# A four-layer chain on one core: the last layer's downward filters as eight 64x32 tiles, with a new order of the side work

### What does this kernel compute?

```python
# L0: attention over the rows of each channel map
Q, K, V = conv1x1(x, Wq), conv1x1(x, Wk), conv1x1(x, Wv)       # 128 channels each
y = softmax(Q @ K.T) @ V                                        # 32x32 per channel
x = batchnorm(conv1x1(y, Wr)) + x
# L1: 8 heads of 32 channels, attention over 1024 pixels
q, k, v = split(w_qkv @ group_norm(x))
x = x + w_proj @ (softmax((q*s).T @ (k*s)) @ v) + b_proj
# L2: linear attention
xn = group_norm(x);  k, v = split(kv_w @ xn + kv_b)
out = (softmax(k, pixels) @ v.T) applied to softmax(k, channels)
x = xn + out_w @ gelu(group_norm(out)) + out_b
# L3: filtered leaky ReLU
x = x + bias
x = fir_up(x, axis=W); x = fir_up(x, axis=H)                    # 32x32 -> 64x64, 12 taps
x = leaky_relu(x, 0.2) * sqrt(2)
x = fir_down(x, axis=W); x = fir_down(x, axis=H)                # 64x64 -> 32x32, 12 taps
```

### What does the change do?

The two products of each downward filter with 128-row weights become eight products with 64-row, 32-column weights. `hd` has two items for each ct instead of four and `wd` one instead of two; each item fills banks 6 and 7 (row half g goes to bank g). The number of products in the program rises from 8 to 16 for each ct's `hd` and from 4 to 8 for its `wd`, each over 512 columns as before.

To match, a second upward matrix `up_w` is loaded and scaled once, `wu`'s columns come out in another order, `hu`'s items are numbered so that one needs only one half of `wu`'s result, the turn into `d1` is two of 512 columns for each `hd` item with a stride of 16 elements instead of 32, and the turn into `o3` reads runs of 16 elements from the two banks in alternation.

The tables `SIDE`, `BANK`, `TAIL`, `TAIL_BANK` and the list in `bank_free` are replaced as a whole. In the new order the first items of a period stand in slot 0 (before: 1); `copy_x` is in slot 8 (before: 10), `l0qa` in 18 (before: 13); corr0, corr1, av0 and av1 are in slots 21, 21, 22 and 23 (before: 21, 21, 25, 27).

```diff
 SIDE = {
-    1: ["q1a"], 2: ["q1b"], 3: ["proj0a", "proj0b", "proj1a"], 5: ["stats2a", "proj1b", "stats2b", "k1a", "k1b"],
...
-    16: ["l0ka", "kmax1"], 17: ["rmax1", "l0kb", "kmaxT"], 18: ["kmaxS"], 19: ["flipq", "flipk", "l0va", "l0vb"],
-    20: ["flipv"], 21: ["corr0", "qe1", "corr1", "ksub0", "soft0a", "soft0b", "ksub1", "kexp0", "soft1", "kexp1"],
-    22: ["qn0", "ctx0a", "ctx0b"], 24: ["soft2a"], 25: ["soft2b", "av0"], 26: ["qn1"], 27: ["av1", "y0a", "y0b"],
...
-    45: ["wu00"], 46: ["wu01"], 47: ["hu00", "rows3"], 48: ["hu01"], 49: ["hu02", "zt1"],
-    50: ["hu03"], 51: ["hd00a", "hd00b"], 52: ["hd01a"], 53: ["hd01b"], 54: ["wd0a", "wd0b"],
-    55: ["wu10"], 56: ["wu11"], 57: ["hu10"], 58: ["hu11"], 59: ["hd10a"], 60: ["hu12"],
-    61: ["turn4", "hu13", "rows4"], 62: ["hd10b", "hd11a", "hd11b"], 63: ["wd1a", "wd1b"],
+    0: ["q1a", "proj0a"], 1: ["proj0b"], 2: ["proj1a"], 3: ["stats2a", "q1b"], 4: ["proj1b"],
...
+    19: ["kmax0", "l0qb", "qe0", "rmax1", "l0ka", "l0kb", "flipq"], 20: ["l0va", "flipk", "kmax1", "l0vb"],
+    21: ["kmaxT", "corr0", "corr1", "flipv", "soft0a", "soft0b", "soft1", "qe1"],
+    22: ["soft2a", "kmaxS", "ksub0", "av0", "kexp0", "ksub1", "soft2b", "y0a", "kexp1"],
+    23: ["qn0", "qn1", "av1", "ctx0a", "y0b"], 24: ["ctx0b"], 25: ["rows1", "y0t", "ctx1a", "ctx1b"], 26: ["qT0a"],
...
+    41: ["z0a", "z0b"], 43: ["z1a"], 44: ["zt0", "z1b"], 45: ["turn3"], 46: ["wu00", "hu00"], 47: ["wu01"],
+    48: ["hu01"], 49: ["hu02", "zt1"], 50: ["hu03"], 51: ["hd00"], 52: ["wu10"], 53: ["rows3", "wu11"], 54: ["hu10"],
+    55: ["hd01"], 56: ["hu11"], 57: ["wd0"], 58: ["hu12"], 59: ["hd10"], 60: ["hu13"], 61: ["turn4", "hd11"],
+    62: ["rows4"], 63: ["wd1"],
 }
...
+            def short_turned(i, ct, p):
...
+                dve.wait_ge(hd_mm.sem, hd_mm(i, 2 * ct + p + 1))
+                for g in range(2):
+                    dve.transpose(d1[:, p, g * HALF:(g + 1) * HALF].rearrange("p (h c) -> p c h", h=H),
+                                  ps[:, bank_of(f"hd{ct}{p}", i) + g, :].rearrange("p (c w) -> p c w", w=W))\
+                        .then_inc(d1_ok.sem, 1)
...
             def tall(i, ct, q):
 
-                if q == 0:
-                    pe.wait_ge(u1_ok.sem, u1_ok(i, 2 * ct + 2))
...
+                p, half = q // 2, q % 2
+                if p == 0:
+                    pe.wait_ge(u1_ok.sem, u1_ok(i, 2 * ct + half + 1))
...
-            def short(i, ct, half, p):
-
-                pe.wait_ge(u2_in.sem, u2_in(i, 4 * ct + 2 * half + p + 1))
-                for g in range(2):
-                    ins = pe.matmul(ps[64 * g:64 * g + 64, bank_of(f"hd{ct}{half}{'ab'[p]}", i), :], dn_m[:, :],
-                                    u2[:, half, p, g, :], start=True, stop=True)
+            def short(i, ct, p):
+
+                pe.wait_ge(u2_in.sem, u2_in(i, 4 * ct + 2 * p + 2))
+                for j in range(4):
+                    for g in range(2):
+                        rows = slice(64 * g, 64 * g + 64)
+                        ins = pe.matmul(ps[32 * j:32 * j + 32, bank_of(f"hd{ct}{p}", i) + g, :], dn_m[rows, :],
+                                        u2[rows, p, j // 2, j % 2, :], start=True, stop=True)
                 ins.then_inc(hd_mm.sem, 1)
...
+                for cb in range(4):
+                    for half in range(2):
+                        rows = slice(64 * half, 64 * half + 64)
+                        ins = pe.matmul(ps[32 * cb:32 * cb + 32, bank_of(f"wd{ct}", i) + half, :], dn_m[rows, :],
+                                        d1[rows, cb // 2, (cb % 2) * HALF:(cb % 2 + 1) * HALF], start=True, stop=True)
```

More of the change, by code:

```diff
@@ L337, in chain_kernel @@
                  (wv1, weights["wv1"]), (wp1, weights["wp1"]), (wkv2, weights["wkv2"]), (wo2, weights["wo2"]),
[L338 to L339 removed]
+                 (avg16, consts["avg16"]), (up_w, filters["up_w"]), (up_m, filters["up_m"]), (dn_m, filters["dn_m"])]
+        PREP_V = 6
         PREP_P = 5
@@ L1249, in bank_free @@
                         pe.wait_ge(row_ok.sem, row_ok(b, 2))
-                elif name == "l0qa":
-                    if b is None:
-                        pass
-                    elif b is not None and i is None:
-                        pe.wait_ge(v1_ok.sem, v1_ok(b, 4))
-                    else:
-                        pe.wait_ge(kv_ok.sem, kv_ok(i, 10))
                 elif name == "kv6":
@@ L1264, in bank_free @@
                         pe.wait_ge(gn_v[1].sem, gn_v[1](i, 6))
-                    elif b is not None and j is None:
-                        pe.wait_ge(kv_ok.sem, kv_ok(i, 10))
-                    else:
-                        pe.wait_ge(l0_sb.sem, l0_sb(j, 1))
-                elif name == "l0qb":
+                    else:
+                        pe.wait_ge(kv_ok.sem, kv_ok(i, 12))
+                elif name == "v1b":
+                    if i is None:
+                        pe.wait_ge(v1_ok.sem, v1_ok(b, 3))
+                    else:
+                        pe.wait_ge(kv_ok.sem, kv_ok(i, 14))
+                elif name == "l0qa":
                     if b is None:
@@ L1290, in bank_free @@
                     else:
-                        pe.wait_ge(l0_sb.sem, l0_sb(j, 3))
+                        pe.wait_ge(l0_sb.sem, l0_sb(j, 5))
+                elif name == "corr0":
+                    pe.wait_ge(l0_sb.sem, l0_sb(j, 6))
+                elif name == "corr1":
+                    if b is None:
+                        pe.wait_ge(l0_sb.sem, l0_sb(j, 5))
+                    elif b is not None and i is None:
+                        pe.wait_ge(l0_sb.sem, l0_sb(j, 5))
+                    else:
+                        pe.wait_ge(cmc_ok.sem, cmc_ok(i, 1))
                 elif name == "kmaxS":
@@ L1331, in bank_free @@
                     else:
-                        pe.wait_ge(ctx_ok.sem, ctx_ok(i, 1))
+                        pe.wait_ge(cmb_ok.sem, cmb_ok(i, 1))
+                elif name == "ctx0a":
+                    if b is None:
+                        pe.wait_ge(kv_ok.sem, kv_ok(i, 6))
+                    elif b is not None and j is None:
+                        pe.wait_ge(cmc_ok.sem, cmc_ok(i, 1))
+                    else:
+                        pe.wait_ge(y0_ok.sem, y0_ok(j, 1))
                 elif name == "ctx1a":
@@ L1408, in bank_free @@
                         pe.wait_ge(res0.sem, res0(j, 4))
+                elif name == "norm1a":
+                    if b is None:
+                        pe.wait_ge(res0.sem, res0(j, 3))
+                    elif b is not None and i is None:
+                        pe.wait_ge(res0.sem, res0(j, 3))
+                    else:
+                        pe.wait_ge(o2_ok.sem, o2_ok(i, 1))
                 elif name == "o21a":
@@ L1412, in bank_free @@
                     else:
+                        pe.wait_ge(o2_ok.sem, o2_ok(i, 2))
+                elif name == "o21b":
+                    if b is None:
+                        pe.wait_ge(ctx_ok.sem, ctx_ok(i, 2))
+                    elif b is not None and j is None:
                         pe.wait_ge(o2_ok.sem, o2_ok(i, 1))
-                elif name == "norm1a":
+                    else:
+                        pe.wait_ge(gn_v[0].sem, gn_v[0](j, 7))
+                elif name == "q0a":
                     if b is None:
@@ L1732, in wide @@
                     rows = slice(64 * p, 64 * p + 64)
-                    ins = pe.matmul(ps[:, bank_of(f"wu{ct}{half}", i) + p, :], up_m[rows, :], t1[rows, ct, half * HALF:(half + 1) * HALF],
+                    ins = pe.matmul(ps[:, bank_of(f"wu{ct}{half}", i) + p, :], up_w[rows, :], t1[rows, ct, half * HALF:(half + 1) * HALF],
                                     start=True, stop=True)
@@ L1744, in tall @@
+                for a in range(2):
+                    rows = slice(64 * a, 64 * a + 64)
+                    ins = pe.matmul(ps[:, bank_of(f"hu{ct}{q}", i) + a, :], up_m[rows, :], u1[rows, half, p * HALF:(p + 1) * HALF],
                                     start=True, stop=True)
                 ins.then_inc(hu_mm.sem, 1)
-            def short(i, ct, half, p):
-                pe.wait_ge(u2_in.sem, u2_in(i, 4 * ct + 2 * half + p + 1))
-                for g in range(2):
-                    ins = pe.matmul(ps[64 * g:64 * g + 64, bank_of(f"hd{ct}{half}{'ab'[p]}", i), :], dn_m[:, :],
-                                    u2[:, half, p, g, :], start=True, stop=True)
-                ins.then_inc(hd_mm.sem, 1)
@@ L1899 @@
     wide = toeplitz(a[L3 + "up_filter"], 2 * np.arange(W)[:, None] - np.arange(UPH)[None] + 6)
-    arrays["up_m"] = np.zeros((2, 2, W, 2, UPH), np.float32)
-    arrays["up_m"][:, 0, :, 0] = arrays["up_m"][:, 1, :, 1] = wide
-    arrays["up_m"] = arrays["up_m"].reshape(P, P)
-    arrays["dn_m"] = np.zeros((2, UPH, 2, W), np.float32)
+    up = np.zeros((2, 2, W, 2, 2, W), np.float32)
+    for g in range(2):
+        up[:, g, :, g] = wide.reshape(W, 2, W)
+    arrays["up_m"] = up.reshape(P, P)
```

(4 more changed lines are left out.)

320 lines of the change are left out of this document (119 added, 201 removed), and 34 rows, old and new, of tables (BANK, SIDE, TAIL, TAIL_BANK).

### What did one profiled run look like?

The page is one execution under the profiler, slowest core; times in us unless marked ns, Lnnn a source line. Parts: engine busy times, 40 slices in busy tenths (PEclk is TensorE's granted clock), DMA queues, the critical chain, the costliest instruction groups (busy, mean ns, idle before and its releaser), DMA issues.

```text
span 3769.7 us, 60230 instructions
## 1 busy us (share of the span) xinstructions
PE 3572.7 (95%) x22401; PEld 1773.8 (47%) x22401; DVE 2739.3 (73%) x4891; ACT 2968.4 (79%) x6992; POOL 41.4 (1%) x57
## 2 busy tenths in 40 slices
PE   6999999999999999999999999999999999999987
PEld 3445545354453545545354454545545354454423
DVE  5667778677777877778677787867778677787645
ACT  2888888888788887888878788887878878788852
POOL 0000000000000000000000000000000000000000
PEclk7889999999999999999999999999999999999998
DMA  2212120121211112120121211112120121211000
GB/s 78 60 40 63 41 71 7 51 60 40 73 38 37 44 43 68 40 71 12 48 58 46 68 38 46 34 44 67 41 72 13 48 56 46 68 38 48 21 17 12
DMA packets 75523, 175.79 MB, mean 47 GB/s; under 512 B 16352, under 2 KB 19040, under 8 KB 73184
## 3 DMA queue, kind: packets, MB, share of 16 engines
q1 hardware_dynamic: 74512, 170.69, 16.6%
q10 hardware_dynamic: 720, 1.26, 0.1%
HBM read 36.62 MB, written 17.30 MB: 14 GB/s over the span
## 4 chain that ended last, share of the span: by engine, by line
PE 80%; ACT 10%; DVE 6%; issue 3%; DMA 0%; SPq 0%; ACTq 0%; POOL 0%; DVEq 0%; POOLq 0%
PE ps L1081 30%; PE ps L1150 12%; PE ps L1109 11%; PE ps L1129 10%; ACT ps L963 5%; PE ps L1701 3%; PE ps L1751 3%; ACT u L1027 2%; ACT prob L954 2%; PE ps L1733 2%; PE ps L1636 2%; PE ps L1648 2%; PE ps L1760 2%; DVE mxh L665 1%; PE ps L1743 1%
## 5 line engine op out<-in xcount | busy, mean ns | idle before, releaser
L665 DVE TENSOR_REDUCE mxh<-ps 128x1 f32<-128x512 f32 x2048 | 1306.9, 679 | 297.9 <-PE ps L1129 291.4
L963 ACT ACTIVATE ps<-ps,mxh 128x512 f32<-128x512 f32 x2048 | 1371.1, 679 | 155.0 <-DVE mxh L665 132.4
L954 ACT ACTIVATE prob<-ps 128x512 f32<-128x512 f32 x2048 | 1124.7, 613 | 316.9 <-PE ps L1109 309.8
L1109 PE MATMUL ps<-qs,ks 97*128 97x512 f32 x2048 | 880.7, 507 | 10.6 <-ACT prob L954 10.5
L1129 PE MATMUL ps<-ks,qs 96*128 96x512 f32 x2048 | 690.6, 413 | 23.9 <-ACT ps L963 15.7
L1109 PEld LDWEIGHTS ps<-qs,ks 97*128 97x128 f32 x2048 | 348.6, 192 | 560.2 <-issue 297.5
L1150 PE MATMUL ps<-prob,vo 128*32 128x512 f32 x4096 | 566.2, 626 | 0.2 <-ACT prob L954 0.2
L1129 PEld LDWEIGHTS ps<-ks,qs 96*128 96x128 f32 x2048 | 396.1, 194 | 166.2 <-ACT ps L963 61.5
L963 ACT ACTIVATION_READ_ACCUMULATOR ps<-ps,mxh 128x1 f32 x2048 | 454.3, 222 | 0.0
L1081 PE MATMUL ps<-xn,wqk 128*128 128x512 f32 x512 | 246.2, 614 | 13.3 <-DVE lo L648 9.3
L1081 PE MATMUL ps<-wkv,xn 128*128 128x512 f32 x512 | 245.0, 608 | 3.7 <-DVE xn L592 3.7
(11 more groups left out here) (120 smaller groups left out, 3434.2 us busy)
## 6 DMA issues: line engine op xcount, KB each, us to landing
qs<-hi SPq DMA_DIRECT2D x256, 128.0 KB, 2.4
ks<-hi SPq DMA_DIRECT2D x252, 128.0 KB, 2.3
xb<-in_x SPq DMA_DIRECT2D x32, 512.0 KB, 4.4
qs<-lo SPq DMA_DIRECT2D x128, 128.0 KB, 2.4
xa<-xb SPq DMA_DIRECT2D x16, 1024.0 KB, 4.7
recs<-recd SPq DMA_DIRECT2D x64, 256.0 KB
out<-xn SPq DMA_DIRECT2D x32, 512.0 KB, 2.6
ks<-lo SPq DMA_DIRECT2D x126, 128.0 KB, 2.3
```

What stands on the lines that cost most here:

```text
L665: dve.tensor_reduce(mxh[:, k, e:e + 1], ps[:, max_bank(b, at), :], AX_X, ALU.max, negate=True).then_inc(max_ok.sem, 1)
L954: act.activation(prob[:, n % 2, h, :], ps[:, k % 2, :], ACT.Exp).then_inc(p_ok.sem, 1)
L963: act.activation(ps[:, bank, :], ps[:, bank, :], ACT.Exp, bias=mxh[:, k, e:e + 1], accum_out=sumh[:, m // NT % 2, k, e:e + 1]).then_inc(su ...
L1109: pe.matmul(ps[:, k % 2, :], ks[0:STACK + 1, (u // 2) * Q4 + h, s * P:(s + 1) * P], qs[0:STACK + 1, u, h, :], start=True, stop=True).then_ ...
```

### How long did it take before?

| what | us |
|---|---|
| median of 3 runs | 3770.84 |
| the profiled execution | 3771.88 |
| its span, first to last instruction | 3769.7 |
| TensorE busy | 3572.7 (95%) |
| VectorE busy | 2739.3 (73%) |
| ScalarE busy | 2968.4 (79%) |

### Faster or slower?

The edit saved 1.3% of the run time.

The changed kernel takes **3717.59 us** (median of 4 runs, 3707.65 to 3725.55) beside 3767.82 for the kernel before on the same chip: ratio 0.9865, 95% interval 0.9836 to 0.9893, so 50 us or 1.3% faster. The forecast was 3711 (60 us faster) with a range of 3670 to 3762.

What follows compares the result with a forecast made beforehand. A period was taken as bound by what TensorE issues, the filter slots nearly by ScalarE too. Terms -4.4 - 0.5 + 0.5 + 0.5 = -3.9 us, 14 times -55, sixteenth period -3, tail -2: 3711 us, range 3670 to 3762.

Steps and rivals of the forecast that it cites:

- The item, 1.06 (1.00 to 1.20): TensorE's price in us for one eight-tile hd or wd item, with its ends; six items an image.
- Rival B: An item's tiles don't run side by side on TensorE: 1.9 us an item, 3782 us in all, slower; chance 0.05.
- The filter slots, 54.7 against 59.1: Slots 46 to 63 walked: 54.7 us against 59.1 before for the same items, 4.4 less a period.
- the cycle's wait: In hd, hu, hd over three slots TensorE waits 0.8 us for hu's read-out; placed ahead of hd01, hd10 and hd11.
- The d1 turn, 0.93 (0.62 to 0.93): VectorE's price in us for one turn into d1 at stride 16, taken the same as at stride 32.
- rival A: The d1 turn gets cheap at stride 16: 1.8 us less a period, 3686 us in all; chance 0.18.
- Slots 0 to 18, -0.5: copy_x and l0qa moved, so the DRAM load is no longer last: 0.5 us less idle behind SP's queue each image.
- Slots 19 to 45, +1.0: Small attention's slots: +0.5 us a period from waits (3.1 against 2.6) and +0.5 from a longer slow clock.
- The wait of 2.0 ahead of av0: TensorE waits 2.0 us because av0 follows corr1 within one slot and VectorE's chain takes some 4.5 us.
- Rival C: TensorE stays at 1.2 GHz from corr0 to ctx0a: up to 5 us more a period, 3781 us in all; chance 0.07.
- Rival D: ScalarE takes over in the filters, 0.2 us lost in each of 18 slots: 3761 us, hardly a change; chance 0.08.
- The ends: Sixteenth period 3 us less, last image's tail 2 less, first period under 0.5 added for loading and scaling up_w.

Runs made afterwards that it cites:

- e2: The change with each hd or wd item as two passes of two tiles (the old item price) in the new order: 3783.67 us, 1.0039 of the kernel before.
- e5: The change with wu00 moved from slot 46 to 45, turn3 to slot 44 and z1b to bank 7: 3699.35 us, 0.9808 of before.
- e9: The change with d1 written in runs and the order undone in VectorE's turn of wd's result: 3691.39 us, 0.9786 of before.
- e7: The change with two unread 128 x 128 x 512 products added ahead of corr1: 3723.43 us, 0.9879 of before.
- e3: The change with each d1 turn cut from 16 channel blocks to 2: 3680.34 us, 0.9770 of before.
- e11: The change with the edits of e5 and e9 together: 3674.93 us, 0.9739 of before.
- e1: The kernel before with eight-tile items in its old order, banks and waits: 3729.23 us, 0.9895 of before.
- e4: The change itself, run again beside other experiments: 3716.51 us, 0.9865 of before.

### Why was the prediction right, and where it was wrong?

The time (3717.59 for 3711) and the cause hold: TensorE's work in the filter slots fell, and most of it was time. The terms hold unevenly, and that the sum came so near is in part luck: errors of +27 and -14 us met in it (last paragraph).

**The item, 1.06 (1.00 to 1.20).** 1.02. Rival B is excluded: at the old price the same order is slower than the kernel before (e2), and the values' 1.00 us was the right row to go by. The rule of the Trainium skill ("TensorE: Matmul & The Clock Gate", Part 3, "The mechanism") that a weight load overlaps a running matmul only in another row group would, as rival B reads it, have had the tiles of one row half run one after another, 1.9 us or more for an item; the item takes 1.02, and the measurement decides.

**The filter slots, 54.7 against 59.1.** Measured 55.8. Slots 51 to 63 were walked at 38.1 and take 38.3. Nearly all of the error is slot 46: 5.6 by the walk, 6.57 measured. Its wait of 1.4 was right (1.44); the step that failed is the 1.12 for its logits and maxima, which took 1.93. Slot 45 had become short, 1.51 us, ScalarE needs 2.27 for a half-step, and its debt fell into slot 46. The walk started at slot 46 as if ScalarE were free. e5 bears it out: with wu00 in slot 45, which then takes 3.39, the logits and maxima of slot 46 take 1.13. The text also put the cycle's wait ahead of hd01 and hd10; it is 0.02 and 0.15 there, and 0.58 ahead of wd0, where the walk's own 2.95 for slot 57 had it.

**The d1 turn, 0.93 (0.62 to 0.93).** 1036 ns after, 1079 before (means of one turn; a pair goes from 1.86 to 1.80, start to start), so rival A is out: a step of 16 values costs nearly what 32 does, as the note on 16-byte lines that the prediction cites (the Trainium skill, "SBUF — State Buffer", "Door 1: The DMA port swizzle") would have it; the trace agrees for writes. The forecast for the case, -1.8 a period, was right: e9 removes the step and gets -1.9.

**Slots 0 to 18, -0.5.** Nothing came of this term. The step that failed is the reading of a group's row: the 7.5 us behind SP's queue were taken as 16 waits of 0.5. The groups after have it unchanged, with copy_x and l0qa where the change put them:

```profile
L1081 PE MATMUL ps<-xb,wq 128*128 128x512 f32 x384 | 178.1, 608 | 7.5 <-SPq L438 7.5
```

It is one wait at the program's start, in both kernels. A count of waits would have shown it, and TensorE without idle time in these slots contradicted it already. What this stage may have saved beyond the items that left it, 0.5, has another cause, which I don't know.

**Slots 19 to 45, +1.0.** +0.3 in the profiled run. The wait of 2.0 ahead of av0 does not stand in the change (slot 22 idles 0.63): the clock is low there for 4.7 us a period, and the slowed work covers it. With the clock up it is there: 1.24 in e7, and 1.22 in period 13 of the change, where the clock falls only later. The walk had it too long because it put kmaxS's copy into av0's chain, where the turn of the weights comes last, and because TensorE's own work there is 2.84 and not 2.5. TensorE's idle time in the stage still grew by 0.6 (2.2 to 2.8), partly inside av0's small products, where the profile shows nothing that they wait for. The clock was sized too small: 4.9 us a period at 1.2 GHz before, 8.5 after, some periods with 3 to 7 and others with 10 to 14, and this stage takes 101.7 us in one period and 107.8 in another. Rival C was this mechanism with three times the size; a straight line through the fourteen periods has 0.4 to 0.5 us for each us at 1.2 GHz, so some 1.7 of its 5. So the step that failed is to add the wait and the clock as if they were apart: a wait for VectorE and a slow TensorE lie on top of one another, as C's own counter-argument had it. Idle time and clock as measured would make +2.3 and not +0.3; where the other 2 us went no run separates.

**Rival D, ScalarE takes over.** Not in the change, where the turn of d1 stands first (e3). In e11 ScalarE's busy time is the longest in these slots (49.39 of 50.67 us), which suggests it and does not show it. Its price of 3761 lay 10 us under the kernel before, so by the prediction's own 7.5 us it belonged with faster, not with no change.

**The ends.** The sixteenth period gave 7.3 for 3: before, its slots 0 to 18 took 67.78 with TensorE idle for 2.9 and at 0.96 of the clock, since kmaxT and kmaxS stood there with no L0 work beside them (1.77 of the 2.9 is kmaxT waiting for VectorE's maxima); after, 61.32 with no idle time. e1, in the old order, has 66.95, so it is the order. The last image's tail gave 1.7 for 2 (4.9 in e4). The first period became 3.6 longer in the profiled run and 1.6 in e4; I have no cause for that.

Against the sum of -60: the filter slots, mostly slot 46, +15, slots 0 to 18 +7, slots 19 to 45 -10, the sixteenth period -4, the first and its start +5. That makes -47 where the profiled run has -46.

### What carries over to other kernels?

Walk an order from a few slots ahead of the change with every engine's debt in it: a shortened slot moves its half-step's ScalarE work into the next one. Before adding a wait for another engine to the cost of a slow clock, ask whether one hides the other: a clock that is given back can come out as waiting. When an order of two-bank items loses to waits, look for the turn or the read-out that ends the cycle and ask on which side of it the step can lie: here it was free where VectorE reads PSUM and dear where VectorE writes or TensorE reads. A group's idle sum is many waits or one; its count decides.
